# Copying q and k out of PSUM before squaring them, in a transformer block on one core

## The chip, the cores and the metric

The kernel runs on one core of a Trainium2 chip. The metric is the device time of one execution in microseconds; where several executions were timed, their median counts. Engines are named as in the profile: PE is TensorE, ACT is ScalarE, DVE is VectorE, POOL is GpSimd, SP is SyncE, which here only issues DMAs.

## The reference

The input `x` is 8 sequences of 512 tokens of width 128. It is layer-normalised; the output is `x`, plus a causal single-head attention of the normalised input, plus a stack of six layers on the normalised input. Nearly all of the time goes into the stack:

```python
def attn_layer(x, Wqkv, qs, ksc, Wo):            # 16 heads of 64
    q, k, v = split(x @ Wqkv)                    # 128 -> 3 x 1024
    q = l2norm(q) * qs                           # per head
    k = l2norm(k) * ksc
    q = q * cos * scale + rotate_half(q) * sin * scale
    k = k * cos * inv + rotate_half(k) * sin * inv
    return local_attention(q, k, v) @ Wo         # windows of 32, one window back

def ffn_layer(x, g, bln, W1, b1, W2, b2):
    a, gate = split((layernorm(x) * g + bln) @ W1 + b1)
    return a * gelu(gate) @ W2 + b2

for i in range(6):
    x = attn_layer(shift_tokens(x), ...) + x
    x = ffn_layer(shift_tokens(x), ...) + x
x_in + attention(layernorm(x_in)) + x
```

The norm of a head of q or k is a scalar per token and head, so it commutes with the rotation: the kernel rotates the raw projection, sums its squares at the same time, and multiplies by the reciprocal root later.

## The kernel before

The stack is cut into bodies, one for each layer and sequence, 48 in all. A body has four tiles of 128 tokens, and each tile two halves of eight heads: a **unit** `u` is one tile and one half, 128 tokens by 512 columns. There are 8 units to a body (`n` from 0 to 7) and 384 in all. Every engine runs the same hand-written software pipeline, one `for n in range(UPB)` loop for each engine, in which iteration `n` holds work of units of different ages: the projection of unit `n`, the v projection of unit `n-2`, the multiplication by the norms of unit `n-6`, the transposes and scores of unit `n-7`, the softmax and the product with v of unit `n-9`, the transposes of its output at `n-10`, the product with `Wo` of a finished tile at `n-12`. The feed-forward part of older bodies is spread over fixed places of the same loop. Within an engine the order is exactly the order of the code. Engines meet through counting semaphores.

For q (`kind` 0) and for k (`kind` 1) of each unit the steps are:

- PE, `project` (L456): three products of 512 columns into the PSUM bank of the kind. The bank is written again one unit later, when `rotated` says that the previous unit's rotation has read it.
- ACT, `square` (L694, L696): the square of the bank into `sq`, then the copy of the bank into `qk`, a ring of buffers in SBUF. It signals `squared` and `qk_copied`.
- DVE, `rotary` (L913): reads the bank with its halves swapped, times the sine table, into `t2`. It waits for `qk_copied`. `sums_of_squares` (L922) follows behind at most one small step of the root iteration (L939 to L985) and reduces `sq` to eight sums a token. It waits for `squared`.
- POOL, `add`: the cosine product in place on the ring buffer (L1187), then the sum with `t2` (L1190). Six units later `mul` (L1200) multiplies by the roots.
- PE transposes q and k of unit `n-7` (L463, `ps<-ident,qk`); ACT copies them out as `qT` (L728) and `kT` (L735, L736). The two banks of all transposes alternate, so the transposes of the softmax weights (L463, `ps<-ident,dsub`) wait until `qT` has left the bank, and at `n` = 3 so do the transposes of a finished sequence for the layer norm (L463, `ps<-ident,xs`).

The order of ACT within an iteration is: the exponential of unit `n-9` (L719), `square` of q, `qT`, `kT`, the copies for the layer norm where due, a gate chunk (L708) where due, `pT` (L754), `square` of k, the v copy (L765), the high part of the next tile on even `n` (L675), `oT` (L790), another gate chunk where due. At `n` = 1 the Gelu of a whole sequence (L795) ends the iteration, with a table load ahead of it and one behind it, ahead of the next exponential. At one place ACT reads what it has itself just written: in the layer norm's second half L777 writes `xn` and L779 reads it, with a wait in between:

```python
nc.scalar.activation(xn, ps[:, t_bank("lnb", n), :], ACT.Identity, ...).then_inc(clb, 1)
act.wait_ge(clb, g - 1)
nc.scalar.activation(xn_hi[:, :], xn, ACT.Copy).then_inc(xnh_ready, 1)
```

The 64 products of the scores (L481) and the 64 of the attention output (L501) use a quarter of the array's columns each and have their own weight loads.

Of the kernel before, what the change touches and what calls it, by code (L numbers as in the profile page):

```python
# [34 lines left out]
ACT, ALU, AX = mybir.ActivationFunctionType, mybir.AluOpType, mybir.AxisListType  # L35
# [20 lines left out]
RING = 8  # L56


def build(nc, X, Wq, Wk, Wv, Wqkv, q_scale, k_scale, Wo, ln_g, ln_b, W1, b1, W2, b2,
          rot_tables, window_mask, causal_mask, eye, eye_bf, out):  # L60
    ctx = ExitStack()
    with ctx:
        def sb(name, shape, dt=F32):
            return ctx.enter_context(nc.sbuf_tensor(name, shape, dt))

        def sem(name):
            return ctx.enter_context(nc.semaphore(name))
# [23 lines left out]
        sq = sb("sq", [128, 2, 512])  # L91
        t2 = sb("t2", [128, 2, 2, 512])
        qk = sb("qk", [128, RING, 2, 512])
# [37 lines left out]
        ps = ctx.enter_context(nc.psum_tensor("ps", [128, 8, 512], F32))  # L131
        P_BANK, T_BANK, S_BANK, W1B = (0, 1, 6), (2, 3), 4, ps[:, 7, :]
# [3 lines left out]
        projected, projected_v, squared, rotated, reduced = sem("projected"), sem("projected_v"), sem("squared"), sem("rotated"), sem("reduced")  # L136
        qk_copied, cos_done = sem("qk_copied"), sem("cos_done")
# [3 lines left out]
        tq, tk, tp, to, tlf, tlb = (sem(f"transposed_{x}") for x in ("q", "k", "p", "o", "ln", "lnb"))  # L141
# [30 lines left out]
        def wait(e, s, value):  # L172

            if value > 0:
                e.wait_ge(s, value)
# [5 lines left out]
        def live(i, total):  # L181
            return 0 <= i < total

        def bodies(body):


            for g in range(BODIES):
                body(g, g % BATCH, g // BATCH)
            body(BODIES, 0, None)
            body(BODIES + 1, 1, None)  # L190
            body(BODIES + 2, 2, None)
# [19 lines left out]
        def unit(g, n, lag):  # L211
            return g * UPB + (n - lag)

        def slot(n, lag, size):
            return (n - lag) % size
# [4 lines left out]
        def tslot(n, lag):  # L220
            return (n - lag) % UPB // 2
# [56 lines left out]
        def state(b, lo, width, part=slice(0, 128)):  # L278
            return xs[part, bass.ds(b * SW + lo, width)]
# [11 lines left out]
        def view_v(c):  # L291
            return c.rearrange("p (a d) -> p a d", d=DH)
# [364 lines left out]
        def _(act):  # L657
# [30 lines left out]
            def square(g, n, kind):  # L688

                u = unit(g, n, 0)  # L690
                act.wait_ge(projected, 2 * u + kind + 1)
                wait(act, reduced, 2 * u + kind - 1)
                x = ps[:, P_BANK[kind], :]
                nc.scalar.activation(sq[:, kind, :], x, ACT.Square).then_inc(squared, 1)  # L694
                wait(act, tk if kind else tq, u - RING + 1)
                nc.scalar.activation(qk[:, slot(n, 0, RING), kind, :], x, ACT.Copy).then_inc(qk_copied, 1)  # L696

            def gate_copy(g, b, layer, n, place):

# [10 lines left out]
            def body(g, b, layer):  # L710
                for n in range(UPB):
# [10 lines left out]
                    if now:  # L722
                        square(g, n, 0)
# [31 lines left out]
                    if now:  # L755
                        square(g, n, 1)
# [410 lines left out]
        @block.gpsimd  # L1167
        def _(pool):


            for buf in (xs, kT, v_sb, gate):
                last = nc.gpsimd.memset(buf[:], 0.0)
            last.then_inc(zeroed, 1)

            def low_part(g, b, t):

                pool.wait_ge(xh_ready, g * TILES + (t + 1))
                nc.gpsimd.tensor_tensor(xl[:, t * 128:t * 128 + 128], state(b, t * 128, 128), xh[:, t * 128:t * 128 + 128].bitcast(F32), ALU.subtract).then_inc(xl_ready, 1)  # L1178

            def add(g, n, kind):  # L1180

                u, s = unit(g, n, 0), slot(n, 0, 2)
                t, y = tslot(n, 0), qk[:, slot(n, 0, RING), kind, :]
                x = view_v(y)
                pool.wait_ge(qk_copied, 2 * u + kind + 1)
                cos = rot[:, 2 * kind, t, :].rearrange("p (o d) -> p o d", o=1).to_broadcast([128, 8, DH])
                nc.gpsimd.tensor_tensor(x, x, cos, ALU.mult).then_inc(cos_done, 1)  # L1187
                pool.wait_ge(cos_done, 2 * u + kind + 1)
                pool.wait_ge(rotated, 2 * u + kind + 1)
                nc.gpsimd.tensor_tensor(y, y, t2[:, s, kind, :], ALU.add).then_inc(summed, 1)  # L1190

            def mul(g, n, kind):

                u, s = unit(g, n, M_LAG), slot(n, M_LAG, RING)
                pool.wait_ge(newton, (u // GROUP + 1) * ROUND)
                pool.wait_ge(summed, 2 * u + kind + 1)
                x = view_v(qk[:, s, kind, :])
                col = 16 * (u % GROUP) + 8 * kind
                r = rn[:, u // GROUP % 2, col:col + 8].rearrange("p (h o) -> p h o", o=1).to_broadcast([128, 8, DH])
                nc.gpsimd.tensor_tensor(x, x, r, ALU.mult).then_inc(normed, 1)  # L1200

            def body(g, b, layer):
                for n in range(UPB):
                    now, ffn = live(unit(g, n, 0), NUNITS), live(g - 2, BODIES)
                    if live(unit(g, n, M_LAG), NUNITS):
                        mul(g, n, 0)
                        mul(g, n, 1)
                    if b == 0 and n == 0 and layer is not None:
                        pool.wait_ge(rot_ready, layer + 1)
                    if now:  # L1210
                        add(g, n, 0)
                    if n % 2 == 0:
                        if n < UPB - 2 and now:
                            low_part(g, b, n // 2 + 1)
                        elif n == UPB - 2 and live(g + 1, BODIES):
                            low_part(g + 1, (b + 1) % BATCH, 0)
                    if now:
                        add(g, n, 1)
                    if n == LNB_AT and ffn:
                        pool.wait_ge(xnh_ready, g - 1)  # L1220
                        nc.gpsimd.tensor_tensor(xn_lo[:, :], xn, xn_hi[:, :].bitcast(F32), ALU.subtract).then_inc(xnl_ready, 1)

            low_part(0, 0, 0)
            bodies(body)
# [45 lines left out]
```

## Time and profile before

| | |
|---|---|
| median of 3 runs | 3584.65 us (3578.86 to 3590.77) |
| the profiled execution | 3575.18 us |
| its span in the profile | 3573.3 us |
| granted clock of TensorE, mean | 0.985 |
| PE / DVE / ACT / POOL busy | 89% / 82% / 72% / 80% |
| HBM traffic | 7 GB/s over the span |

The span is what the rows below add up to; the profiled execution is 1.9 us longer than its span, and 9.5 us shorter than the median. A busy share is an average over the whole span; the chain of waits is the list of pieces of work, followed back from the last instruction, that set its end. "issue" in it is time in which the engine waited for nothing that the profile shows. L numbers are lines of the kernel before.

### The profile page before, as it was taken

Reading aid. Unit: us, or ns where it says so; the run is one execution under the profiler, and the core shown is the slowest. Engines: PE = TensorE matmul, PEld = TensorE weight load, DVE = VectorE, ACT = ScalarE, POOL = GpSimd, SP = SyncE. Lnnn points to the kernel's source line nnn. Section 1 sums busy time; section 2 is a strip of 40 time slices with the busy share of each in tenths; the row PEclk is TensorE's granted clock in tenths of the full one; section 3 lists DMA queues with packets and bytes.
Section 4 is the critical chain, followed back from the end, with each engine's and each line's share of the span. In section 5 each row is a group of like instructions: output and inputs, shape, how many; then the busy total and the mean of one; then the engine's idle time right before and its main releaser. Section 6 shows DMA issues by size and latency. Waiting matters only on the chain.

```text
span 3573.3 us, 157676 instructions
## 1 busy us (share of the span) xinstructions
PE 3172.1 (89%) x64656; PEld 2544.7 (71%) x64656; DVE 2922.0 (82%) x6588; ACT 2586.0 (72%) x4953; POOL 2874.6 (80%) x2552
## 2 busy tenths in 40 slices
PE   3899998999898999899999899899898899999968
PEld 2777777777677777777777777777677777777745
DVE  7788889888788888788888788888788988888856
ACT  3677777777677778677777677777777777777745
POOL 5998888888788888788888788888888888888700
PEclk9999999999999999999999999999999999999999
DMA  2123222222222222222222222222222222222201
GB/s 87 50 70 88 62 62 64 69 71 76 71 62 62 68 64 65 81 62 63 69 69 65 80 66 62 62 68 65 83 63 64 60 77 64 62 62 62 73 25 39
DMA packets 165670, 235.35 MB, mean 66 GB/s; under 512 B 44006, under 2 KB 64996, under 8 KB 164196
## 3 DMA queue, kind: packets, MB, share of 16 engines
q1 hardware_dynamic: 164964, 225.30, 24.1%
q8 instruction: 520, 8.52, 1.0%
q14 instruction: 186, 1.52, 0.1%
HBM read 21.75 MB, written 2.10 MB: 7 GB/s over the span
## 4 chain that ended last, share of the span: by engine, by line
PE 49%; issue 18%; ACT 16%; DVE 12%; POOL 4%; DVEq 0%; ACTq 0%; DMA 0%; POOLq 0%
PE ps L456 13%; PE ps L463 11%; PE ps L501 5%; PE ps L481 5%; PE ps L575 5%; PE ps L540 4%; ACT qk L696 3%; PE ps L513 3%; DVE t L913 2%; ACT sq L694 2%; DVE roots L939 2%; ACT qT L728 2%; ACT L719 2%; POOL qk L1187 2%; DVE o_sb L1033 1%
## 5 line engine op out<-in xcount | busy, mean ns | idle before, releaser
L1187 POOL TENSOR_TENSOR qk<-qk,rot 128x512 f32<-128x512 f32 x768 | 985.3, 1283 | 139.2 <-ACT qk L696 131.6
L1190 POOL TENSOR_TENSOR qk<-qk,t 128x512 f32<-128x512 f32 x768 | 987.1, 1285 | 81.1 <-DVE t L913 23.3
L1200 POOL TENSOR_TENSOR qk<-qk,roots 128x512 f32<-128x512 f32 x768 | 786.6, 1046 | 10.8 <-DVE roots L985 7.0
L694 ACT ACTIVATE sq<-ps 128x512 f32<-128x512 f32 x768 | 455.4, 593 | 423.2 <-PE ps L456 420.3
L913 DVE TENSOR_TENSOR t<-ps,rot 128x512 f32<-128x512 f32 x768 | 527.2, 686 | 264.9 <-ACT qk L696 258.2
L456 PE MATMUL ps<-wqkv_hi,xh 128*128 128x512 f32 x1152 | 567.7, 493 | 23.7 <-DVE t L913 10.1
L922 DVE TENSOR_REDUCE roots<-sq 128x8 f32<-128x512 f32 x768 | 518.4, 675 | 0.0
L501 PE MATMUL ps<-vw,pT 64*32 64x64 f32 x24576 | 357.6, 224 | 156.7 <-issue 154.4
L463 PE MATMUL ps<-ident,qk 128*128 128x128 f32 x3072 | 468.6, 275 | 25.2 <-POOL qk L1200 11.2
L463 PEld LDWEIGHTS ps<-ident,qk 128*128 128x128 f32 x3072 | 384.7, 142 | 138.5 <-issue 25.0
L754 ACT ACTIVATE pT<-ps 128x512 f32<-128x512 f32 x384 | 228.8, 596 | 328.2 <-PE ps L463 327.1
L456 PE MATMUL ps<-wqkv_lo,xh 128*128 128x512 f32 x1152 | 462.5, 401 | 1.6 <-issue 1.6
L456 PE MATMUL ps<-wqkv_hi,xl 128*128 128x512 f32 x1152 | 462.8, 402 | 0.4 <-issue 0.4
L696 ACT ACTIVATE qk<-ps 128x512 f32<-128x512 f32 x768 | 459.7, 599 | 0.0
L501 PEld LDWEIGHTS ps<-vw,pT 64*32 64x32 f32 x24576 | 285.8, 105 | 197.1 <-issue 177.5
L1100 DVE TENSOR_REDUCE smax<-ps 128x8 f32<-128x512 f32 x384 | 260.9, 679 | 181.1 <-PE ps L501 180.2
L575 PE MATMUL ps<-oT,wo_sb 128*128 128x128 f32 x3072 | 375.2, 275 | 1.1 <-ACT gate L708 0.9
L575 PEld LDWEIGHTS ps<-oT,wo_sb 128*128 128x128 f32 x3072 | 358.7, 192 | 1.8 <-issue 1.8
L481 PE MATMUL ps<-kT,qT 64*32 64x64 f32 x24576 | 332.2, 225 | 0.0
L481 PEld LDWEIGHTS ps<-kT,qT 64*32 64x32 f32 x24576 | 270.1, 105 | 81.2 <-issue 81.1
L1178 POOL TENSOR_TENSOR xl<-xs,xh 128x128 fp32r<-128x128 f32 x192 | 85.2, 444 | 279.0 <-ACT xh L675 241.8
L463 PE MATMUL ps<-ident,dsub 128*128 128x128 f32 x1536 | 232.3, 274 | 67.4 <-ACT qT L728 66.6
(117 smaller groups left out, 6377.8 us busy)
## 6 DMA issues: line engine op xcount, KB each, us to landing
vw<-v_sb SPq DMA_DIRECT2D x1152, 128.0 KB
vw<-v_sb SPq DMA_DIRECT2D x768, 64.0 KB, 2.0
wqkv_raw<-L_ffn_Wqkv SPq DMA_DIRECT2D x6, 1536.0 KB, 6.8
qk<-L_attn_X SPq DMA_DIRECT2D x16, 256.0 KB, 2.7
wo_sb<-L_ffn_Wo SPq DMA_DIRECT2D x6, 512.0 KB, 3.9
out<-t SPq DMA_DIRECT2D x8, 256.0 KB, 2.3
w_raw<-L_ffn_W SPq DMA_DIRECT2D x6, 341.0 KB, 6.9
w_sb<-L_ffn_W SPq DMA_DIRECT2D x12, 57.0 KB
```

The source lines that it names most:

```text
L456: m = nc.tensor.matmul(bank, lhs[i], rhs[i], start=i == 0, stop=i == 2)
L463: m = nc.tensor.transpose(ps[:, t_bank(kind, n), i * 128:i * 128 + 128], source[:, i * 128:i * 128 + 128], ident[:, :])
L481: m = nc.tensor.matmul(ps[WIN * w:WIN * w + WIN, S_BANK + par, hp * 64:hp * 64 + 64], qT[rows, s, hp, WIN * w:WIN * w + WIN], kt[rows, hp, ...
L501: m = nc.tensor.matmul(ps[WIN * w:WIN * w + WIN, S_BANK + par, 256 + hp * 64:320 + hp * 64], pT[rows, s, hp, WIN * w:WIN * w + WIN], vw[ro ...
L575: m = nc.tensor.matmul(W1B[:, 0:128], wo_sb[:, c, :], oT[:, s, c, :], start=c == 0, stop=c == 7)
L694: nc.scalar.activation(sq[:, kind, :], x, ACT.Square).then_inc(squared, 1)
L696: nc.scalar.activation(qk[:, slot(n, 0, RING), kind, :], x, ACT.Copy).then_inc(qk_copied, 1)
L913: nc.vector.tensor_tensor(t2[:, s, kind, :].rearrange("p (h a d) -> p h a d", a=2, d=DH // 2), x, sin, ALU.mult).then_inc(rotated, 1)
L922: nc.vector.tensor_reduce(n2[:, n // GROUP, col:col + 8], view_v(sq[:, kind, :]), AX.X, ALU.add).then_inc(reduced, 1)
L1187: nc.gpsimd.tensor_tensor(x, x, cos, ALU.mult).then_inc(cos_done, 1)
L1190: nc.gpsimd.tensor_tensor(y, y, t2[:, s, kind, :], ALU.add).then_inc(summed, 1)
L1200: nc.gpsimd.tensor_tensor(x, x, r, ALU.mult).then_inc(normed, 1)
```

## The change

In ACT's `square` the copy comes first, and the square reads the copy in SBUF in place of the PSUM bank; between the two ACT waits for its own semaphore `qk_copied`. The wait for the ring slot (`tk`, `tq`) goes ahead of the copy, which is now the first of the pair. In POOL's `add` the cosine product, which overwrites the ring buffer, waits for `squared` besides `qk_copied`. DVE's and PE's code is the same.

```diff
@@ ScalarE, square(g, n, kind)
                 act.wait_ge(projected, 2 * u + kind + 1)
+                y = qk[:, slot(n, 0, RING), kind, :]
+                wait(act, tk if kind else tq, u - RING + 1)
+                nc.scalar.activation(y, ps[:, P_BANK[kind], :], ACT.Copy).then_inc(qk_copied, 1)
+                act.wait_ge(qk_copied, 2 * u + kind + 1)
                 wait(act, reduced, 2 * u + kind - 1)
-                x = ps[:, P_BANK[kind], :]
-                nc.scalar.activation(sq[:, kind, :], x, ACT.Square).then_inc(squared, 1)
-                wait(act, tk if kind else tq, u - RING + 1)
-                nc.scalar.activation(qk[:, slot(n, 0, RING), kind, :], x, ACT.Copy).then_inc(qk_copied, 1)
+                nc.scalar.activation(sq[:, kind, :], y, ACT.Square).then_inc(squared, 1)
@@ GpSimd, add(g, n, kind)
                 pool.wait_ge(qk_copied, 2 * u + kind + 1)
+                pool.wait_ge(squared, 2 * u + kind + 1)
```

On ACT, an iteration's middle before, from one copy of `pT` past the next `qT` (names are output<-input, and in brackets the semaphores that an instruction waits for):

```order
L754 ACTIVATE pT<-ps 128x512 [waits attended,transposed_p]
L694 ACTIVATE sq<-ps 128x512 [waits reduced,projected]
L696 ACTIVATE qk<-ps 128x512 [waits transposed_k]
L765 ACTIVATE v_sb<-ps 128x512 [waits projected_v]
L790 ACTIVATE oT<-ps 128x512 [waits transposed_o]
L719 ACTIVATE dsub<-dsub 128x512 [waits subbed]
L694 ACTIVATE sq<-ps 128x512 [waits reduced,projected]
L696 ACTIVATE qk<-ps 128x512 [waits transposed_q]
L728 ACTIVATE qT<-ps 128x512 [waits scored,transposed_q]
```

and the same place in the changed kernel:

```order
L755 ACTIVATE pT<-ps 128x512 [waits attended,transposed_p]
L694 ACTIVATE qk<-ps 128x512 [waits transposed_k,projected]
L697 ACTIVATE sq<-qk 128x512 [waits reduced,qk_copied]
L766 ACTIVATE v_sb<-ps 128x512 [waits projected_v]
L791 ACTIVATE oT<-ps 128x512 [waits transposed_o]
L720 ACTIVATE dsub<-dsub 128x512 [waits subbed]
L694 ACTIVATE qk<-ps 128x512 [waits transposed_q,projected]
L697 ACTIVATE sq<-qk 128x512 [waits reduced,qk_copied]
L729 ACTIVATE qT<-ps 128x512 [waits scored,transposed_q]
```

The pair is turned round; the second of it reads `qk`, which the first wrote, and waits for it. Everything else keeps its place.

On POOL, in the middle of a body, before:

```order
L1187 TENSOR_TENSOR qk<-qk,rot 128x512 [waits qk_copied]
L1190 TENSOR_TENSOR qk<-qk,t 128x512 [waits rotated,cos_done]
L1178 TENSOR_TENSOR xl<-xs,xh 128x128 [waits xh_ready]
L1187 TENSOR_TENSOR qk<-qk,rot 128x512 [waits qk_copied]
L1190 TENSOR_TENSOR qk<-qk,t 128x512 [waits rotated,cos_done]
```

and in the changed kernel:

```order
L1189 TENSOR_TENSOR qk<-qk,rot 128x512 [waits squared,qk_copied]
L1192 TENSOR_TENSOR qk<-qk,t 128x512 [waits rotated,cos_done]
L1179 TENSOR_TENSOR xl<-xs,xh 128x128 [waits xh_ready]
L1189 TENSOR_TENSOR qk<-qk,rot 128x512 [waits squared,qk_copied]
L1192 TENSOR_TENSOR qk<-qk,t 128x512 [waits rotated,cos_done]
```

No instruction moves there; the cosine product has a second wait.

## Rows read from the trace of the kernel before

**Rows 1.** The page, part 1: busy us, share and instructions of each engine.
```profile
PE 3172.1 (89%) x64656; PEld 2544.7 (71%) x64656; DVE 2922.0 (82%) x6588; ACT 2586.0 (72%) x4953; POOL 2874.6 (80%) x2552
```
**Rows 2.** The chain that ended last, whole span, shares by line.
```profile
by line: issue 18.1%; PE ps L456 12.7%; PE ps L463 11.1%; PE ps L501 5.3%; PE ps L481 4.9%; PE ps L575 4.6%; PE ps L540 3.6%; ACT qk L696 3.3%; PE ps L513 3.2%; DVE t L913 2.0%; ACT sq L694 1.9%; DVE roots L939 1.8%; ACT qT L728 1.8%; ACT L
```
**Rows 3.** The page, part 5: groups; busy, mean ns | idle before, releaser.
```profile
L694 ACT ACTIVATE sq<-ps 128x512 f32<-128x512 f32 x768 | 455.4, 593 | 423.2 <-PE ps L456 420.3
L696 ACT ACTIVATE qk<-ps 128x512 f32<-128x512 f32 x768 | 459.7, 599 | 0.0
L913 DVE TENSOR_TENSOR t<-ps,rot 128x512 f32<-128x512 f32 x768 | 527.2, 686 | 264.9 <-ACT qk L696 258.2
L1187 POOL TENSOR_TENSOR qk<-qk,rot 128x512 f32<-128x512 f32 x768 | 985.3, 1283 | 139.2 <-ACT qk L696 131.6
```
**Rows 4.** The view of waits: us in total, times, longest us.
```profile
PE ps L501 <- issue: 154.4, 112, 8.2
PE ps L463 <- ACT qT L728: 75.1, 97, 2.6
DVE t L913 <- ACT qk L696: 258.2, 299, 6.7
PE ps L456 <- DVE t L913: 10.1, 10, 2.0
```
**Rows 5.** Timeline of ACT round a Gelu: start us, us, instruction [idle before <-releaser].
```profile
1555.80 0.60 ACT L694 ACTIVATE sq<-ps 128x512 f32<-128x512 f32 x1 [0.53 <-PE ps L456]
...
1559.14 0.60 ACT L694 ACTIVATE sq<-ps 128x512 f32<-128x512 f32 x1
1559.62 0.61 ACT L696 ACTIVATE qk<-ps 128x512 f32<-128x512 f32 x1
...
1565.89 0.63 ACT L719 ACTIVATE dsub<-dsub 128x512 f32<-128x512 f32 x1
1566.42 0.58 ACT L694 ACTIVATE sq<-ps 128x512 f32<-128x512 f32 x1
1566.90 0.59 ACT L696 ACTIVATE qk<-ps 128x512 f32<-128x512 f32 x1
1567.38 0.60 ACT L728 ACTIVATE qT<-ps 128x512 f32<-128x512 f32 x1
```
**Rows 6.** Timeline of PE, same stretch and another body.
```profile
1568.12 0.63 PE L463 MATMUL ps<-ident,dsub 128*128 128x128 f32 x4 [1.60 <-ACT qT L728]
...
1575.41 0.63 PE L463 MATMUL ps<-ident,xs 128*128 128x128 f32 x4 [0.19 <-ACT qT L728]
...
1709.85 0.68 PE L463 MATMUL ps<-ident,dsub 128*128 128x128 f32 x4 [2.34 <-ACT qT L728]
```
**Rows 7.** Timeline of ACT at the layer norm's own-result read.
```profile
210.56 0.78 ACT L777 ACTIVATE xt<-ps,lnb_sb,lng_sb 128x512 f32<-128x512 f32 x1
211.37 0.63 ACT L779 ACTIVATE xn_hi<-xt 128x512 fp32r<-128x512 f32 x1
```
**Rows 8.** Timeline of DVE round the same Gelu.
```profile
1567.52 0.69 DVE L913 TENSOR_TENSOR t<-ps,rot 128x512 f32<-128x512 f32 x1 [2.28 <-ACT qk L696]
1568.13 0.68 DVE L922 TENSOR_REDUCE roots<-sq 128x8 f32<-128x512 f32 x1
```
**Rows 9.** Timeline of PE: the attention output behind each of the two transposes.
```profile
1570.80 0.67 PE L501 MATMUL ps<-vw,pT 64*32 64x64 f32 x43
...
1713.99 0.85 PE L501 MATMUL ps<-vw,pT 64*32 64x64 f32 x64
```
**Rows 10.** Windows: busy us (instructions) of each engine, PEclk, DMA share, GB/s.
```profile
1568.00:1571.00 3.00, 2.88 (x103) 2.48 (x110) 2.48 (x6) 2.85 (x8) 2.12 (x2) 1.00 0.02 5
1709.80:1712.80 3.00, 2.95 (x13) 2.33 (x13) 2.44 (x7) 2.80 (x8) 2.05 (x2) 0.58 0.00 0
2832.80:2835.80 3.00, 3.00 (x13) 2.27 (x13) 2.46 (x7) 2.83 (x8) 2.00 (x2) 0.58 0.03 5
2271.00:2274.00 3.00, 2.91 (x106) 2.49 (x110) 2.48 (x7) 2.85 (x8) 2.09 (x2) 1.00 0.00 0
```

## The prediction

> **What bounds the kernel now.** I read the busy shares first. PE leads with 89%, DVE has 82%, POOL 80%, and ACT, on which the change is made, 72% [rows 1]. By that alone one would say that ACT has time to spare. The chain over the whole span says otherwise in part: most of it is PE's products, but the copy of q or k is 3.3% of it and the square 1.9%, the rotation on DVE only 2.0% [rows 2]. So the kernel is bound by PE for most of the time and by ACT in places.
>
> Where are the places? The waits show it [rows 4]. PE's largest idle time has no releaser: 154 us ahead of L501, within its 64 products. The next is 75.1 us in 97 waits for the copy `qT`. They are of two kinds. One, 35 times (from 240.46 to 3379.76 us, 59 us in all, most of them 1.5 to 1.8 us long), stands at `n` = 2, behind the Gelu: the first of rows 6 is one, 1.60 us. Most of the others are the transposes for the layer norm at `n` = 3, each 0.18 or 0.19 us: the second of rows 6. In both PE waits for `qT`, and on ACT `qT` stands right behind the pair of q.
>
> Round the Gelu ACT runs through without idle time from the square at 1555.80 to `qT` at 1567.38 [rows 5]. Three pairs lie in that stretch: q of `n` = 1, k of `n` = 1, q of `n` = 2. At `n` = 3 one pair lies between PE's projection and `qT`.
>
> The other pairs mostly have slack: ahead of the square ACT idles 423 us for PE's projection [rows 3]. On DVE the reader should see 258.2 us in 299 waits ahead of the rotation, all for the copy [rows 3, 4]. That is what this change can give back.
>
> **The change part by part.** No instruction comes or goes, no DMA moves, PE's and DVE's order stays.
>
> *The pair gets longer on ACT.* Before, its halves overlap: the square starts at 1559.14 and the copy at 1559.62, 0.48 us later, though each lasts 0.60 [rows 5]. Now the square must wait until the copy is written. The nearest row is ACT's one read of its own result: L777 starts at 210.56 and lasts 0.78, L779 starts at 211.37, 0.03 after its end [rows 7]. So the square will start 0.60 + 0.03 = 0.63 us after the copy, 0.15 later than the second half starts now. Then the square reads SBUF. The nearest row is the exponential, SBUF to SBUF: 0.63 to 0.66 us long, and its successor starts 0.53 us behind it (1565.89, 1566.42) where behind a PSUM reader it is 0.48 (1566.90, 1567.38) [rows 5]. That is 0.05 more. Together **0.20 us a pair**. The ends: if only the lost overlap counts (0.12) and half of the rest, 0.15; if the handover to oneself takes what a handover to PE takes (`qT` ends at 1567.98, PE starts at 1568.12, 0.14) [rows 5, 6], 0.31. I take 0.20, since rows 7 are the same engine and the same kind of wait. The Trainium skill, ScalarE: Activation LUTs, What ACT_TABLE_LOAD costs, has back-to-back ACTIVATEs overlap by about 93 ns and names no other loss; by that alone a pair would cost 0.09 and the next term be 19 us. The trace has 0.12 of overlap, and the handover besides, so its rows decide.
>
> *How many pairs count.* 768 pairs × 0.20 are 154 us of ACT, and most fall into its idle time. On the chain the copies have 3.3% of 3573.3 us, 118 us, at 0.49 to 0.6 each 200 to 240 of them; counted piece by piece there are 228, of which 126 run on into `qT`, 74 into the v copy, 25 into DVE's rotation and 3 into POOL. The first two make 200 × 0.20 = **+40 us**. By bodies it comes out alike: 48 × (3 pairs at the Gelu + 1 at the layer norm) × 0.20 = 38 us. PE's stall behind the Gelu should grow from 1.6 to 2.2 us, the one at `n` = 3 from 0.18 to 0.38. A chain is a path that stays in place when its pieces get longer, so this is hard to escape, unless its waits were read wrongly. At the ends it is 30 and 62.
>
> *The rotation starts sooner.* Its wait ends with the copy: 0.48 + 0.60 = 1.08 us behind the pair's start before, 0.60 now, a gain of 0.48. The reduction of the squares follows the rotation by 0.61 us [rows 8]. It will find the square ready 0.03 + 0.63 us after the copy's end, and with a handover of 0.03 starts 0.69 behind that end in place of 0.64; so 0.43 of the gain is left. It counts where the chain runs from the copy into DVE: 25 × 0.43 = **-11 us**. Elsewhere the 299 waits get shorter and DVE waits for something else next, mostly PE. PE itself waits only 10.1 us for the rotation [rows 4].
>
> *The cosine product starts later.* It must wait for the square now: 0.63 + 0.63 = 1.26 us behind the pair's start, 1.08 before, so 0.18 later, where it waits at all. The sum behind it finds the rotation ready sooner. Only 3 chain pieces run from the copy into POOL, so **+1 us**. What covers the rest is POOL's own backlog: its 768 cosine products waited 139 us in all [rows 3], 0.18 each on average. Six units lie between the sum and the multiplication by the roots.
>
> *The granted clock.* PE fell to the lower of its two levels, 1.2 GHz, for part of a window behind the stall of 2.34 us (PEclk 0.58 over 3 us), and behind one of 2.64 us at 2832.80, but not behind another of 2.64 at 2271.09 nor behind the 1.60 us one (both 1.00) [rows 6, 10]. The steps from the transposes to L501 took 1713.99 - 1709.85 = 4.14 us in place of 1570.80 - 1568.12 = 2.68 [rows 6, 9]: 1.46 us each time. The 32 shorter Gelu stalls, none followed by the lower clock, become 1.7 to 2.4 us. How many tip cannot be read from the trace: between none (0 us) and all 35 (51 us). I take one in six, near the low end because most stay below 2.34: 6 × 1.46 = **+9 us**.
>
> Sum: 40 - 11 + 1 + 9 = **+39 us** on the profiled execution of 3575.18, 3614. The median of the shown runs is 9.5 above that execution, and the result will be a median too, so 3584.65 + 39 = **3624 us**, 1.1% slower. A difference of 0.3%, 11 us, is about what a measurement can tell from none.
>
> **The rivals.**
>
> 1. *Faster: the rotation's gain passes through.* DVE has 299 waits for the copy, and 299 × 0.43 = 129 us could be freed. If DVE's stretches with the root iteration and the layer norm set the end more often than the chain shows, the gain counts there. It decides from 40 / 0.43 = 93 of the 299 on. With 150: 64 - 40 = 24 us faster, 3561. For it: DVE is 82% busy [rows 1]. Against it: 25 pieces of the chain, not 93, and PE hardly waits for DVE. 5%.
> 2. *No change: the pair costs nothing that counts.* The Trainium skill, Advanced Engine Details and Errata, The Read-Write Bubble, says of ScalarE and VectorE that accesses are not pipelined between instructions, so that the latency shows as a bubble anyway. Worked out from the rows, that would mean that neighbours never overlap and a dependent neighbour costs nothing more: 200 × 0.05 - 11 = -1 us, 3584. The rows are against it: 0.48 from start to start at a length of 0.60 [rows 5]. The other way to the same end is that PE's waits without a releaser (154 us) shrink as ACT delays it, since that work is done while PE waits. Together 8%.
> 3. *PE's clock.* All the Gelu stalls tip: 40 - 11 + 1 + 51 = 81 us, 3666. For it: two of the three stalls above 2.3 us tipped. Against it: most of the new stalls are shorter. 10%.
> 4. *POOL becomes the bound.* It is 80% busy, and if all of its waiting cosine products (109 waits in the view of waits, 131.6 us) were on the path, each 0.18 later, that is 20 us on top, 3644; with a backlog built up for every product up to 768 × 0.18 = 138 us, which nothing in its idle time supports. 5%.
>
> **How the numbers follow.** My forecast has 72%, with 3606 to 3645 as its own range (pair at 0.15 to 0.25, clock falls 3 to 15 times). The rivals have 5, 8, 10 and 5%. The time is that of the forecast, 3624. The range 3598 to 3662 leaves out rival 1, most of rival 2 and half of rival 3, less than 2 in 10. Slower by over 0.3%: 72 + 10 + 5 = 87%. Within 0.3%: rival 2, 8%. Faster: 5%.
>
> **What would show it.** Right: the square behind the copy starts 0.63 us after it and lasts 0.63 to 0.66; ACT is busy some 40 us more in all; PE's waits for `qT` grow from 75 to about 115 us, with 2.2 us behind the Gelu and 0.38 at `n` = 3; DVE's waits for the copy fall from 258 us to about 130; the mean granted clock falls a little. Wrong: PE's waits for `qT` stay at 75 us (the chain was misread), or they grow and the span doesn't (the time was made up by DVE or by the waits without releaser), or the square starts 0.48 us behind the copy.

## The result, and the profile after

The changed kernel runs in **3610.96 us** (median of 5 runs, 3603.82 to 3612.99), the kernel before in 3581.65 us (median of 5, 3573.73 to 3590.77). The ratio is **1.0079, 95% interval 1.0059 to 1.0100**: slower by 0.8%, some 28 us. 3624 us, slower by 39, was forecast, with 3598 to 3662 as the range. The profiled execution took 3608.64 us, its span is 3606.8 us, 33.5 more than before; the mean granted clock is 0.977 where it was 0.985.

The page of the changed kernel, parts 1 and 5 (lines are one or two higher than before; L694 is the copy now, L697 the square, L914 the rotation, L923 the reduction of the squares, L1189 the cosine product):

```profile
PE 3193.5 (89%) x64656; PEld 2559.2 (71%) x64656; DVE 2914.1 (81%) x6588; ACT 2659.4 (74%) x4953; POOL 2875.7 (80%) x2552
...
L1189 POOL TENSOR_TENSOR qk<-qk,rot 128x512 f32<-128x512 f32 x768 | 986.9, 1285 | 163.2 <-DVE t L914 117.4
...
L694 ACT ACTIVATE qk<-ps 128x512 f32<-128x512 f32 x768 | 455.7, 593 | 368.1 <-PE ps L456 368.0
L914 DVE TENSOR_TENSOR t<-ps,rot 128x512 f32<-128x512 f32 x768 | 526.6, 686 | 197.7 <-ACT qk L694 186.3
...
L697 ACT ACTIVATE sq<-qk 128x512 f32<-128x512 f32 x768 | 485.3, 632 | 24.4
```

Beside [rows 1, 3]: the square became 39 ns longer when it reads SBUF (632 ns, 593 before). ACT is busy 73 us more. Its idle time ahead of the pair fell from 423 to 368 us, DVE's ahead of the rotation from 265 to 198, and POOL's ahead of the cosine product rose from 139 to 163. The page puts that last wait down to the rotation, for which the cosine product does not wait. Where POOL waits there, it starts 1.40 us behind the pair's start in the median, 0.14 behind the square's end, and it does the same in the run below that holds the rotation back, so it is the square that it waits for (1.16 us behind the pair's start before). PE's busy time rose by 21 us, although it does the same work.

The view of waits of the changed kernel:

```profile
DVE smax L1101 <- PE ps L501: 258.2, 179, 9.2
DVE t L914 <- ACT qk L694: 186.3, 164, 6.5
...
PE ps L501 <- issue: 135.3, 106, 8.0
...
PE ps L463 <- ACT qT L729: 101.3, 96, 3.0
```

and one line of the kernel before:

```profile
DVE smax L1100 <- PE ps L501: 180.2, 122, 8.9
```

Against [rows 4]: PE's waits for `qT` went from 75.1 us (97 waits) to 101.3 (96), the largest growth of any of PE's waits. Of the 26 us, 19 are ahead of the transposes of `dsub` (66.6 to 85.6) and 7 ahead of those for the layer norm (8.5 to 15.8). Its waits ahead of L501 without a releaser went the other way, from 154.4 to 135.3 us. DVE's waits for the copy fell from 299 to 164 in number and by 72 us; its waits for PE ahead of `smax` rose by 78 us. What DVE no longer waits for the copy it waits, by and large, for PE.

The timeline of ACT at a Gelu, the one that answers to [rows 5]:

```profile
1571.02 0.60 ACT L694 ACTIVATE qk<-ps 128x512 f32<-128x512 f32 x1 [0.38 <-PE ps L456]
1571.65 0.63 ACT L697 ACTIVATE sq<-qk 128x512 f32<-128x512 f32 x1
1572.19 0.58 ACT L729 ACTIVATE qT<-ps 128x512 f32<-128x512 f32 x1
1572.67 0.27 ACT L736 ACTIVATE kT<-ps 128x128 f32<-128x128 f32 x1
...
1573.89 0.60 ACT L755 ACTIVATE pT<-ps 128x512 f32<-128x512 f32 x1
...
1581.84 0.58 ACT L694 ACTIVATE qk<-ps 128x512 f32<-128x512 f32 x1
1582.45 0.63 ACT L697 ACTIVATE sq<-qk 128x512 f32<-128x512 f32 x1
1582.99 0.58 ACT L729 ACTIVATE qT<-ps 128x512 f32<-128x512 f32 x1
```

The square starts 0.61 to 0.63 us behind the copy in these two pairs (1571.02 to 1571.65), over all 768 pairs 0.63 in the median, and what follows it starts 0.54 behind it (1571.65 to 1572.19). A pair takes 1.17 us where it took 0.96: **0.21 us more**. The price was right. But the stretch did not grow by three times that. The same stretch before, with PE's transposes of k for which `kT` waits:

```profile
1556.74 0.60 PE L463 MATMUL ps<-ident,qk 128*128 128x128 f32 x4
```
```profile
1556.30 0.59 ACT L696 ACTIVATE qk<-ps 128x512 f32<-128x512 f32 x1
1556.77 0.60 ACT L728 ACTIVATE qT<-ps 128x512 f32<-128x512 f32 x1
1557.38 0.28 ACT L735 ACTIVATE kT<-ps 128x128 f32<-128x128 f32 x1
...
1558.66 0.59 ACT L754 ACTIVATE pT<-ps 128x512 f32<-128x512 f32 x1
```

From the pair's start to `pT` it is 1558.66 - 1555.80 = 2.86 us before and 1573.89 - 1571.02 = 2.87 now. In the kernel before `kT` came 0.61 us behind `qT`, where two neighbours take 0.48: a wait for PE's transposes of k, which end at 1557.34, not listed as idle time, since `qT` was still running. That wait, and a smaller one ahead of the gate chunk, took the whole 0.21 of the first pair. From `pT` to `qT` it is 8.72 before and 9.10 now, 0.38 more: two pairs. It is so at all 47 Gelus: in the median 2.86 and 2.87 us for the first part, 8.71 and 9.10 for the second.

PE at the same place, and at another body, with the windows behind the two stalls:

```profile
1583.71 0.63 PE L463 MATMUL ps<-ident,dsub 128*128 128x128 f32 x4 [2.03 <-ACT qT L729]
...
1591.17 0.63 PE L463 MATMUL ps<-ident,xs 128*128 128x128 f32 x4 [0.35 <-ACT qT L729]
...
2497.31 0.63 PE L463 MATMUL ps<-ident,dsub 128*128 128x128 f32 x4 [1.95 <-ACT qT L729]
```

```profile
2497.30:2500.30 3.00, 2.99 (x18) 2.18 (x19) 2.38 (x6) 2.81 (x7) 2.07 (x2) 0.62 0.02 5
1583.70:1586.70 3.00, 2.99 (x112) 2.55 (x112) 2.38 (x6) 2.81 (x7) 2.08 (x2) 1.00 0.03 8
```

Against [rows 6, 10]: the stall behind the Gelu is 1.9 to 2.2 us now, mostly (1.5 to 1.8 before), the one at the layer norm 0.35 (0.18 before). Behind the stall at 2497.31 the clock fell for part of the window (0.62), behind the slightly longer one at 1583.71 it did not (1.00). Over the whole trace, the lower clock follows 16 of the 51 waits ahead of the transposes of `dsub`, and 2 of 51 before. The time from these transposes to L501 is then 3.3 to 4.6 us in place of 2.7; the excess over 2.68 in these cases adds up to 20 us, and to 3 before. These 16 are called slow cases below; in each run they are counted by the granted clock.

On DVE:

```profile
1582.45 0.69 DVE L914 TENSOR_TENSOR t<-ps,rot 128x512 f32<-128x512 f32 x1 [2.73 <-ACT qk L694]
1583.11 0.69 DVE L923 TENSOR_REDUCE roots<-sq 128x8 f32<-128x512 f32 x1
```

The rotation starts 0.03 us behind the copy's end and the reduction 0.66 behind it, where it was 0.61 [rows 8]: the square is ready just too late, by the 0.05 forecast.

### The profile page after: what moved, and what is told of

Read it like the earlier page. It is cut to its first block, busy times and chain, and to the rows that moved or that the text cites. A ratio compares the mean times of both kernels' runs of the same rounds, so it can differ in the third digit from the quotient of the medians.

```text
span 3606.8 us, 159190 instructions
## 1 busy us (share of the span) xinstructions
PE 3193.5 (89%) x64656; PEld 2559.2 (71%) x64656; DVE 2914.1 (81%) x6588; ACT 2659.4 (74%) x4953; POOL 2875.7 (80%) x2552
## 4 chain that ended last, share of the span: by engine, by line
PE 45%; issue 19%; DVE 16%; ACT 16%; POOL 3%; DVEq 0%; ACTq 0%; DMA 0%; POOLq 0%
PE ps L456 11%; PE ps L463 10%; PE ps L501 5%; PE ps L481 5%; PE ps L575 4%; PE ps L540 4%; ACT qk L694 3%; PE ps L513 3%; DVE t L914 3%; DVE roots L940 2%; ACT qT L729 2%; DVE o_sb L1034 2%; DVE smax L1101 2%; POOL qk L1189 2%; ACT L720 2%
## 5 line engine op out<-in xcount | busy, mean ns | idle before, releaser
L1189 POOL TENSOR_TENSOR qk<-qk,rot 128x512 f32<-128x512 f32 x768 | 986.9, 1285 | 163.2 <-DVE t L914 117.4
L694 ACT ACTIVATE qk<-ps 128x512 f32<-128x512 f32 x768 | 455.7, 593 | 368.1 <-PE ps L456 368.0
L914 DVE TENSOR_TENSOR t<-ps,rot 128x512 f32<-128x512 f32 x768 | 526.6, 686 | 197.7 <-ACT qk L694 186.3
L923 DVE TENSOR_REDUCE roots<-sq 128x8 f32<-128x512 f32 x768 | 521.3, 679 | 0.0
L697 ACT ACTIVATE sq<-qk 128x512 f32<-128x512 f32 x768 | 485.3, 632 | 24.4
L501 PE MATMUL ps<-vw,pT 64*32 64x64 f32 x24576 | 358.1, 225 | 137.4 <-issue 135.3
L501 PEld LDWEIGHTS ps<-vw,pT 64*32 64x32 f32 x24576 | 286.7, 106 | 177.5 <-issue 158.3
```

Source lines behind the costliest of these rows:

```text
L501: m = nc.tensor.matmul(ps[WIN * w:WIN * w + WIN, S_BANK + par, 256 + hp * 64:320 + hp * 64], pT[rows, s, hp, WIN * w:WIN * w + WIN], vw[ro ...
L694: nc.scalar.activation(y, ps[:, P_BANK[kind], :], ACT.Copy).then_inc(qk_copied, 1)
L697: nc.scalar.activation(sq[:, kind, :], y, ACT.Square).then_inc(squared, 1)
L914: nc.vector.tensor_tensor(t2[:, s, kind, :].rearrange("p (h a d) -> p h a d", a=2, d=DH // 2), x, sin, ALU.mult).then_inc(rotated, 1)
L923: nc.vector.tensor_reduce(n2[:, n // GROUP, col:col + 8], view_v(sq[:, kind, :]), AX.X, ALU.add).then_inc(reduced, 1)
```

## The experiments

Theory 1: the loss is the longer pair where PE waits for `qT`, with what the clock does behind it, less what the earlier rotation gives back. Theory 2: it is spread over all pairs, by ACT's load or by POOL's later cosine product. Theories 3 to 5 are about the clock behind the stalls and about the extra instructions that were used to fill them. Each ratio is against runs of the kernel before on the same chip. There were three chips, on which the kernel before took 3587.57, 3580.76 and 3589.54 us, so times and profiles of different chips compare only to some 0.2%.

### The four pairs round the Gelu and the layer norm, kept old

In the first branch of the diff stands the pair of the kernel before, in the second that of the changed kernel.

```diff
@@ square(g, n, kind), in the changed kernel
+if (n, kind) in ((1, 0), (1, 1), (2, 0), (3, 0)):
...
+else:
...
```

> The changed kernel, but the four pairs round the Gelu and the layer norm (both of n = 1, q of n = 2, q of n = 3) in the old order, 32 of 384 pairs of each... in all 4 of a body's 16 pairs. Theory 1 (the loss is the longer pair where PE waits for qT, with the lower clock that follows): PE's waits for qT fall back from 101 to about 75 us, the mean clock to 0.985, the earlier rotation stays in 12 of 16 pairs; 3570 to 3583 us, ratio 0.997 to 1.000. Theory 2 (the loss is spread over all pairs, through POOL's later cosine product or ACT's 160 us more of work): three quarters of the 29 us stay, about 3603 us, ratio 1.006.

Measured: 3584.54 us, ratio **0.9990 (0.9974 to 1.0006)**. (The text speaks of "32 of 384 pairs of each" and then of 4 of a body's 16; the second is what was run.) PE's waits for `qT`, in the view of waits:

```profile
PE ps L463 <- ACT qT L737: 76.6, 97, 2.8
```

The loss is gone, and with it the 26 us of waits. Twelve pairs in sixteen, each 0.21 us longer on ACT and with POOL's cosine product behind the square, cost nothing that can be measured, net of what the earlier rotation gives back there. Theory 2 falls: it forecast 1.006. (ACT's busy time grew by 73 us over all pairs, not by the 160 that the text has.)

### Only those four pairs new

```diff
@@ square(g, n, kind), in the changed kernel
+if (n, kind) not in ((1, 0), (1, 1), (2, 0), (3, 0)):
...
+else:
...
```

> The complement: only the four pairs round the Gelu and the layer norm in the new order, the other 12 of a body in the old. Theory 1: PE's waits for qT rise to about 100 us, the clock falls to about 0.978, and without the earlier rotation elsewhere the time is as high as the changed kernel's or up to 10 us higher: 3610 to 3620 us, ratio 1.008 to 1.011. Theory 2: a quarter of the loss, 3589 us, ratio 1.002.

Measured: 3616.48 us, ratio **1.0083 (1.0063 to 1.0103)**, mean clock of the profiled execution 0.979.

```profile
PE ps L463 <- ACT qT L737: 97.7, 98, 3.0
```

A quarter of the pairs makes all of the loss. The two parts agree with the whole within their intervals: -0.1% and +0.8% beside the change's +0.8%. What the earlier rotation gives in the other twelve pairs does not stand out in either: the interval of the first run includes 1, and this one, without it, is no slower than the changed kernel beyond the noise.

### The square from PSUM, without a wait of its own

The Trainium skill, Advanced Engine Details and Errata, Bank Collisions, has it that ScalarE and VectorE cannot access one PSUM bank within the same partition on the same cycle; no run here tried it. By that rule a square that reads the bank behind the copy puts the rotation behind the square, and this version does so.

```diff
@@ square, in the changed kernel
-act.wait_ge(qk_copied, 2 * u + kind + 1)
-nc.scalar.activation(sq[:, kind, :], y, ACT.Square).then_inc(squared, 1)
+nc.scalar.activation(sq[:, kind, :], ps[:, P_BANK[kind], :], ACT.Square).then_inc(squared, 1)
@@ rotary
-dve.wait_ge(qk_copied, 2 * u + kind + 1)
+dve.wait_ge(squared, 2 * u + kind + 1)
@@ add
-pool.wait_ge(squared, 2 * u + kind + 1)
```

> Copy first, then the square, but the square reads the PSUM bank as before and waits for nothing of its own; since two engines may not read one bank at a time, the rotation waits for the square. The pair is as long as before (0.96 us), the rotation starts as before, only POOL's cosine product may start 0.48 us earlier. Theory 1 (ACT's pair length decides): no change within 5 us, ratio 0.998 to 1.001, PE's waits for qT at 75 us. Theory 2 (POOL's start decides): 10 to 20 us faster than before, ratio 0.995.

Measured: 3575.31 us, ratio **0.9986 (0.9975 to 0.9998)**.

```profile
PE ps L463 <- ACT qT L728: 75.4, 96, 2.6
...
POOL qk L1187 <- ACT qk L694: 91.9, 87, 6.0
```

With the pair as short as before, PE's waits for `qT` are as before. The earlier copy takes 40 us out of POOL's waits for it (131.6 before) and gives some 5 us of time, by the interval 1 to 9: POOL's start of the cosine product, 0.5 us earlier, matters little. The profiled execution of this version (3586.63 us) is the slowest of its ten.

### The same with the wait, and the old order with a wait

```diff
@@ square: first version, order of the change, square from PSUM
+act.wait_ge(qk_copied, 2 * u + kind + 1)
 nc.scalar.activation(sq[:, kind, :], ps[:, P_BANK[kind], :], ACT.Square).then_inc(squared, 1)
@@ square: second version, the kernel before
 nc.scalar.activation(sq[:, kind, :], x, ACT.Square).then_inc(squared, 1)
+act.wait_ge(squared, 2 * u + kind + 1)
 wait(act, tk if kind else tq, u - RING + 1)
```

> As the last one, but the square waits for the copy. The pair is 0.15 us longer than before (0.63 to the square, 0.48 behind it), where the changed kernel's is 0.21 longer; the rotation starts 0.15 later than before. Theory 1: PE's waits for qT at about 95 us, 3602 to 3612 us, ratio 1.006 to 1.009. If the SBUF source and not the handover were what costs: 3582 to 3590 us, ratio 1.000 to 1.002.

> The kernel before, old order, with a wait of ACT for its own square ahead of the copy: the handover alone, 0.15 us a pair, and everything that hangs on the copy 0.15 later. Theory 1: like the last one, 3602 to 3612 us, ratio 1.006 to 1.009. If the order of the two mattered in itself, this one and the last one would differ by more than 5 us.

Measured: 3614.23 us, ratio **1.0095 (1.0081 to 1.0109)**, and 3613.72 us, ratio **1.0082 (1.0068 to 1.0096)**. PE's waits for `qT` in the first and in the second:

```profile
PE ps L463 <- ACT qT L729: 95.0, 97, 2.9
```
```profile
PE ps L463 <- ACT qT L729: 95.4, 96, 2.9
```

One wait of ACT for its own result, nothing else, costs as much as the whole change. The order of the two does not matter: the intervals overlap and the waits are equal. The two also differ in POOL's start: where POOL waits at all, the cosine product starts 0.67 us behind the pair's start in the first and 1.30 in the second, and the first is no faster. The SBUF source is the small part: the changed kernel, which has it, has 101.3 us of waits and these 95. They are as slow as the changed kernel although their pair is shorter. That fits their rotation, which starts 0.15 us later than before the change in place of 0.48 sooner; the next run looks at it.

### The rotation held back

```diff
@@ rotary, in the changed kernel
-dve.wait_ge(qk_copied, 2 * u + kind + 1)
+dve.wait_ge(squared, 2 * u + kind + 1)
```

> The changed kernel, but the rotation waits for the square, so it starts 0.2 us later than before the change and 0.66 later than in the changed kernel. It measures what the earlier rotation gives back. Theory 1 with the prediction's term of 11 us for 0.43 earlier: 11 to 17 us above the changed kernel, 3622 to 3628 us, ratio 1.011 to 1.013. Rival (the earlier rotation gives nothing back, DVE only waits later): as the changed kernel, 3611 us, ratio 1.008.

Measured: 3623.29 us, ratio **1.0117 (1.0102 to 1.0132)**.

```profile
DVE t L914 <- ACT sq L697: 313.4, 322, 6.3
...
PE ps L463 <- ACT qT L729: 100.0, 96, 3.0
```

0.38% or some 14 us above the changed kernel (1.0117 and 1.0079, on different chips, intervals apart), with the same waits for `qT`. So the start of the rotation counts. In proportion, 14 us for 0.66 us of start is 9 us for the forecast's 0.43, against 11 forecast. That is an estimate: this run also starts the rotation 0.18 us later than the kernel before, and no run shows that early and late count alike. By it, the changed kernel would have lost some 1% without the gain.

### Eight extra products in the stall

```diff
@@ PE body, ahead of the transposes that wait for qT (WIDTH 256 or 16)
+if n == 2 and live(unit(g, n, V_LAG), NUNITS):
+    wait(pe, v_copied, unit(g, n, V_LAG))
+    for _ in range(8):
+        nc.tensor.matmul(ps[:, P_BANK[2], 0:WIDTH], ident_b[:, :], mask_w[:, 1, 0:WIDTH], start=True, stop=True, skip_group_check=True)
 wait(pe, expd, unit(g, n, P_LAG) + 1)
```

With 256 columns in the changed kernel and in the kernel before:

> The changed kernel with eight extra 256-column products on PE at n = 2, ahead of the transposes that wait for qT, into the free bank of v (it is overwritten by the v projection). They take about 0.9 us of a stall of 2.1. Theory 3 (about half of the loss is the lower clock behind the longer stalls, 41 slow projections of 1152 in place of 33): the mean clock rises to 0.985 or more, PE's busy time falls by up to 20 us apart from the extra products, 3593 to 3600 us, ratio 1.003 to 1.005. Rival (the loss is the stalls alone and the clock is covered by other waits): 3611 us, ratio 1.008.

> The same eight products in the kernel before. Its Gelu stalls of 1.5 to 1.8 us were followed by the lower clock only twice, so both theories expect little: 3576 to 3583 us, ratio 0.998 to 1.000; clearly above 1.000 would say that the extra products cost time in themselves, and how much.

Measured: 3584.58 us, ratio **0.9987 (0.9971 to 1.0003)**, and 3565.05 us, ratio **0.9920 (0.9892 to 0.9948)**. Both came out below all that was expected. The first alone would have been read as "half of the loss, and more, is the clock": the slow cases behind the Gelu fell from 16 to 1. The second says otherwise. The kernel before, with 2 such cases (behind stalls of 2.34 and 2.64 us, not of 1.5 to 1.8 as its text has it), gained just as much, against both theories. So the products were cut to 16 columns, as many instructions with almost no work:

> The kernel before with the eight extra products cut from 256 to 16 columns: as many instructions, a sixteenth of the columns. With 256 columns it was 0.8% faster although the clock behind the Gelu stalls had nothing to give (3.3 us). Theory 4 (the extra instructions shift where PE's waits without a releaser fall, or fill the stall with decode): the gain stays, ratio 0.990 to 0.996. Theory 5 (the gain is the work of the products, through the clock in places that the Gelu stretch doesn't show): ratio 0.998 to 1.001.

> The changed kernel with the same eight products of 16 columns. With 256 columns it lost all of the change's 0.8% and the slow stretches behind the Gelu fell from 16 to 4. Theory 4: ratio 0.999 to 1.003 with the 16 slow stretches mostly still there. Theory 5: ratio 1.006 to 1.009, slow stretches 12 or more, mean clock 0.978.

Measured: 3561.86 us, ratio **0.9918 (0.9902 to 0.9935)** in the kernel before, and 3585.96 us, ratio **0.9998 (0.9986 to 1.0009)** in the changed one. The waits of the first and of the second:

```profile
PE ps L501 <- issue: 141.7, 107, 8.3
PE ps L463 <- ACT qT L732: 67.4, 93, 2.5
```
```profile
PE ps L501 <- issue: 134.2, 109, 7.3
PE ps L463 <- ACT qT L733: 89.9, 97, 2.8
```

The gain does not hang on the columns. The slow cases are 8 in the second, not mostly still there as Theory 4 had it (and 1, not 4, with 256 columns). From the end of the product with `Wo` to the transposes of `dsub` at `n` = 2 it is 1.60 us in the median in the kernel before and 1.63 and 1.59 with 16 and 256 columns, so the products did not shorten the stall that they fill.

What they do change stays open. In the kernel before, all of PE's waits without a releaser together went from 187.5 us in 144 waits to 169.8 with 16 columns and 174.3 with 256. But in the changed kernel they went from 168.4 to 162.0 and 170.1, though the gain was as large, so they are not the account of it. By place, both kernels are shorter in the same two of a body's eight stretches from one set of these transposes to the next: the one right behind the filled stall (over all bodies 389 to 379 and 377 us before, 405 to 395 and 387 in the changed kernel) and the one four iterations later (538 to 526 and 522, 539 to 527 and 530). No run moved the same instructions to another place, and none had the added wait for `v_copied`, or a shift of all later instructions, without them.

The four runs bear on the share of the clock, though. The change costs 0.9998 / 0.9918 = 1.0081 with 16 columns in both kernels, and 0.9987 / 0.9920 = 1.0068 with 256, where hardly a case of the lower clock is left (1 in the changed kernel and 0 in the other, where 16 columns have 8 and 2). These quotients are worked out and have no interval of their own; the ratios that they come from have 0.1 to 0.3% each. So most of the loss is there without the lower clock. Its own share comes out as some 5 us, and none cannot be told from that, nor is half of the loss, 14 us, quite outside the noise.

### Together

```diff
@@ the square from PSUM without its own wait, as above
+ the eight products of 256 columns, as above
@@ the four pairs kept old, as above
+ the eight products of 256 columns, as above
```

> Copy first, square from PSUM without a wait of its own, rotation behind the square, cosine product behind the copy (the version that ran at 0.9986), with the eight products of 256 columns (0.992 in the kernel before). If the two add: ratio 0.990 to 0.993, 3550 to 3560 us. If both use up the same slack: 0.992 to 0.995.

> The changed order in 12 of a body's 16 pairs, the old one round the Gelu and the layer norm (0.999), with the eight products of 256 columns. If the two add: ratio 0.990 to 0.993. If the longer pairs outside the Gelu become the bound once its stall is filled: 0.994 to 0.998.

Measured: 3556.61 us, ratio **0.9921 (0.9901 to 0.9941)**, and 3564.05 us, ratio **0.9932 (0.9918 to 0.9946)**. The first lies where "the two add" was expected, the second between its two expected ranges. Neither is better, beyond the noise, than the kernel before with the eight products alone (0.9918 and 0.9920). The order of the pair adds nothing that can be measured. No version found is better than the kernel before with eight more instructions on PE.

## Why the prediction was right

**What bounds the kernel.** Right. PE's waits for `qT` behind the Gelu and at the layer norm carry the loss: with these four pairs of sixteen it is there in full, without them it is gone.

**The price of a pair.** Right: 0.63 and 0.54 us against 0.63 and 0.53 forecast, 0.21 in place of 0.20. The one place where ACT read its own result [rows 7] was enough. By the rule of the Trainium skill, ScalarE: Activation LUTs, What ACT_TABLE_LOAD costs, an overlap of about 93 ns lost, it would have been 0.09. The two runs that add only the wait decide against it: the second half starts 0.63 us behind the first in both, 0.15 later than before, and PE's waits for `qT` grow by 20 us, which is 0.14 in each of the 3 x 48 pairs that count.

**How many pairs count.** Too many by a quarter. The step "ACT runs through without idle time from the square at 1555.80 to `qT` at 1567.38", with three pairs in it, failed: there was a wait of 0.13 us between `qT` and `kT`, hidden under the running `qT`, and the first pair went into it. With two pairs at the Gelu and one at the layer norm it is 48 × 3 × 0.21 = 30 us; PE's waits grew by 26. The term of 40 us was mis-sized: counting pieces of the chain took each as rigid, where one of them followed its neighbour closely and yet waited for PE.

**The rotation.** The way is right, the size likely: 11 us forecast, about 9 by the estimate from the run that holds it back. DVE's waits for the copy fell by less than forecast, to 186 us and not to about 130, and what fell there came back as waits for PE. The 0.05 us by which the square is late for the reduction is in the trace.

**The cosine product.** Right to leave at 1 us. POOL's idle time ahead of it grew by 24 us. Starting it 0.5 us sooner gave about 5 us in one comparison, and 0.63 sooner nothing in another.

**The clock.** The forecast was 6 cases of 1.46 us. There were 14 more slow cases, and 17 us more of excess in those stretches; the comparison of the four runs with eight products leaves about 5 us of it in the time. The count was too low: of the 30 stalls of 1.9 us or more, 16 were followed by a slow stretch, where the forecast expected most below 2.34 us to be harmless; the kernel before had only three stalls above 1.8 us of this kind to judge by. The price of one was too high. One trace of that: from these transposes to the next ones, PE's waits without a releaser ahead of L501 fell from 18.6 to 8.3 us, so part of the slow work took the place of waiting. That this is the whole reason is not shown.

**The sum.** With the terms as the runs leave them it is 30 - 9 + 1 + 5 = 27 us, against 28 measured and 39 forecast; the 9 and the 5 are estimates that could be off by about as much as they amount to, so the closeness of 27 to 28 is partly luck. The gap to 39 is for the most part the term of 40. The two profiles divide the 33.5 us between them in another way: PE is busy 21 us more, waits 26 us more for `qT` and 5 more for the rest, and waits 19 us less without a releaser.

**The signs.** The start of the square came as forecast. PE's waits for `qT` reached 101 us where 115 was forecast, the stall at the Gelu 1.9 to 2.2 us (2.2) and the one at the layer norm 0.35 (0.38). ACT's busy time grew by 73 us where 40 was forecast.

**The rivals.** Faster: did not come, although the mechanism is real; only some 9 us pass through, by the estimate. No change: its first form falls with the 0.63 us. Its second form, that waits without a releaser shrink, did happen in part (154.4 to 135.3 us ahead of L501), and did not cover the loss; since they also fall in the runs with extra instructions, their fall need not be caused by the later ACT. PE's clock and POOL as the bound are out by the runs.

## What to carry to other kernels

A producer and a consumer on one engine back to back cost the overlap of the two and the handover, here 0.15 us, and a wait for one's own result is paid wherever another engine stands behind that stretch and no hidden wait within it takes the delay up. Waits too short to be listed, or hidden under a running neighbour, are found by comparing the distance of starts with the usual one. Look for the few places where that is so: here a quarter of the pairs made the loss, and an engine busy 72% of the time was the bound there. When a filler speeds a kernel up, put the same filler into the kernel before as well, and take its work away while the instructions stay, ahead of saying what it cured.

## What the runs showed that was not expected

- Eight PE instructions more in each body, 376 in all, make this kernel 0.8% faster (0.9918, 0.9902 to 0.9935), whether they process 256 or 16 columns and with either order on ACT. PE's waits without a releaser fall by 18 and 13 us in the kernel before, but by 6 or not at all in the changed one; the cause is open.
- The granted clock fell to 1.2 GHz for part of the next stretch behind 16 of the changed kernel's 30 Gelu stalls of 1.9 us or more, most of them between 1.93 and 2.16 us, and behind none of the 29 of 1.3 to 1.8 us in the kernel before. The shortest stall with the lower clock behind it, over all runs, is one of 1.82 us, in the changed kernel with 16 columns.
- A square of 128 x 512 from SBUF takes 632 ns, from PSUM 593; its successor starts 0.54 us behind it, and 0.48 behind one that reads PSUM.
